# One float32r product of 96 stacked rows for the attention densities, its block-diagonal side spread by GpSimd

## The chip, the cores and the metric

One Trainium2 chip, one core. The time is device microseconds (us) of the whole program; three runs of the kernel before took 1362.43, 1370.24 and 1375.29 us (median 1370.24). PE is TensorE, DVE is VectorE, ACT is ScalarE, POOL is GpSimd, SP is SyncE.

## The reference

64 clips of audio features go through a patch embedding with a layer norm (64 tokens of 256 values a clip), one layer of attention with 16 heads of 16 values, and a mixture of four experts of which each token uses two. What the change touches is the denominator of the hyperbolic distance in the attention:

```python
q_norm_sq = jnp.sum(q * q, axis=-1, keepdims=True)
k_norm_sq = jnp.sum(k * k, axis=-1)[:, :, None, :]
qk = jnp.einsum('bhnd,bhmd->bhnm', q, k)
diff_sq = jnp.maximum(q_norm_sq + k_norm_sq - 2.0 * qk, 0.0)
denom = jnp.maximum((1.0 - CURV * q_norm_sq) * (1.0 - CURV * k_norm_sq), 1e-06)
cosh_arg = jnp.maximum(1.0 + 2.0 * CURV * diff_sq / denom, 1.0)
distance = jnp.where(cosh_arg > 1.0, jnp.arccosh(jnp.maximum(cosh_arg, 1.0 + 1e-12)), 0.0)
attn = jax.nn.softmax(-distance, axis=-1)
```

For each head and clip, `denom` is an outer product: a value per key times a value per query.

## The kernel before

The program has two phases. The attention phase (`attention_phase`) works on 16 pairs of tiles; a tile is 128 tokens, that is two clips, and a pair has tiles u = 0 and 1. The mixture phase (`mixture_phase`) follows, 19 blocks of 512 rows; the change leaves it as it is.

The attention phase is software pipelined by hand. `walk` calls `step(i, ...)` on every engine for i = -1 to 17. A step does the front part (embedding, layer norm, projections, transposes: `f = i + 1`) of one pair, the attention part (`a = i`) of the pair before, the back part (values, output projection, router: `b = i - 1`) of the one before that, and the scatter of the routed rows (`route`) of another. Steps -1 to 3 and 14 on are written out; steps 4 to 13 run in a hardware loop, two a turn, where the values that semaphores are compared with stand in registers. There is no planner: on each engine the order of the instructions is the order in the code, and every dependence is a semaphore. I count a step from one addition of the embedding bias on DVE (L564) to the next.

The parts that the change and the prediction touch, in the order of a step:

- DVE, first part: the bias (L564) and statistics, the normalised attention output (L529, L539), the layer norm of the embedding (yg L582, h L586), the gates, the densities' lower bound (`den`, L507), `hn` (L598), the residual (L605), `dsum` = distances + densities for tile 0 (L513), `xrow` (L616), `den` and `dsum` for tile 1. The two inputs of `dsum` are in SBUF.
- ACT takes the square roots of `dist` and `dsum` (`roots`, L774 and L775), and POOL adds them (L928), one instruction of 128 x 1024 a tile, once after each `dsum`.
- DVE, second part, for each tile u of the front pair: values out of PSUM (L627), the norms (`nrm`, a reduction of ACT's squares, L633, and a scale, L637), the norms into `aug` (L643, L644), and 1 - norm with signs, masked by clip, as `xb` (keys, L645) and `yb` (queries, L647). `aug_ready` counts all four of these, and PE waits for it before it transposes `aug` (L441) and makes the query side (L448).
- DVE, third part: the router's ranks (L652 to L686), the probabilities of tile 0 (`probabilities`, L520), two copies of `tk` (L694, L698), then the density operands out of PSUM: `xT` (64 rows x 2 x 128, L704) and `ybd` (64 rows x 1024, L706), which multiplies the 64 x 64 folded query values with a head mask so that each head has its own 64 columns. Then the probabilities of tile 1.
- PE, order in a step: embedding (L349), attention times values (L366), distances of tile 0 (L319), density of tile 0 second half (L327), transposes (L382), density first half, output projection (L391), distances of tile 1, transposes of `hn` (L400), both densities of tile 1, projections (L333, L337), transposes of `xrow` (L421), projections, router (L430), then L441 and L448 for tile 0 and tile 1, transposes of `xb` and folds of `yb` (L454, L456), the router's prefix sums (L464, L465).
- The density product (L327) is `xT[:, u, :]` (64 x 128, stationary) times half of `ybd` (64 x 512, moving), in float32. The 64 rows are tile, clip and head: `xb[:, u, u]` holds tile u's values, the other tile's rows are zero. Four such products a pair. DVE bounds them from below with 1e-6 (L507).
- POOL, order in a step: slots of the routed rows (L891 to L914, fourteen tiny operations in a chain), four indirect DMAs (L922, which wait for the gates), the two additions (L928).

## Time and profile before

| | us |
|---|---|
| median of three runs | 1370.24 |
| lowest, highest run | 1362.43, 1375.29 |
| span of the profiled execution | 1358.7 |
| PE busy (all phases) | 1218.1 |
| DVE busy | 870.3 |
| POOL busy | 364.6 |
| the loop's ten steps in the profiled execution | 365.47 |

The span goes from the first to the last instruction of one profiled execution; it is 3.7 us below the lowest run, 11.5 us below the median. The page divides it into 40 slices of 34 us; the attention phase fills the first 17 or so, and the rest is the mixture phase. The row PEclk there is TensorE's clock as it was granted, in tenths of full speed (2.4 GHz). In answers by time, a line gives the start, the time that the group took, engine, line, operation, tiles and shapes; in brackets stands how long the engine was idle before it and what ended that.

### The profile page before, as it was taken

Reading aid. Unit: us, or ns where it says so; the run is one execution under the profiler, and the core shown is the slowest. Engines: PE = TensorE matmul, PEld = TensorE weight load, DVE = VectorE, ACT = ScalarE, POOL = GpSimd, SP = SyncE. Lnnn points to the kernel's source line nnn. Section 1 sums busy time; section 2 is a strip of 40 time slices with the busy share of each in tenths; the row PEclk is TensorE's granted clock in tenths of the full one; section 3 lists DMA queues with packets and bytes.
Section 4 is the critical chain, followed back from the end, with each engine's and each line's share of the span. In section 5 each row is a group of like instructions: output and inputs, shape, how many; then the busy total and the mean of one; then the engine's idle time right before and its main releaser. Section 6 shows DMA issues by size and latency. Waiting matters only on the chain.

```text
span 1358.7 us, 23282 instructions
## 1 busy us (share of the span) xinstructions
PE 1218.1 (90%) x6712; PEld 1019.5 (75%) x6712; DVE 870.3 (64%) x2078; ACT 709.0 (52%) x1250; POOL 364.6 (27%) x513
## 2 busy tenths in 40 slices
PE   5999999999999999854999999999999999999995
PEld 4677777777777777643888888888888888888884
DVE  6799977888787877644655545655555555565541
ACT  3666666666666555433544544544444444455441
POOL 0124433433333434331012222222111222222222
PEclk9899977889788888756999999999999999999998
DMA  2001101111111110036444444434334444443311
GB/s 82 9 24 43 54 24 40 39 39 39 39 39 39 39 39 33 32 136 214 122 114 112 117 114 124 107 102 110 111 101 123 112 112 112 124 113 96 89 28 20
DMA packets 81704, 107.60 MB, mean 79 GB/s; under 512 B 8704, under 2 KB 55424, under 8 KB 81664
## 3 DMA queue, kind: packets, MB, share of 16 engines
q1 hardware_dynamic: 67648, 88.49, 21.0%
q0 software_dynamic: 14016, 18.62, 7.5%
q8 instruction: 20, 0.33, 0.1%
q14 instruction: 20, 0.16, 0.0%
HBM read 76.29 MB, written 26.59 MB: 76 GB/s over the span
## 4 chain that ended last, share of the span: by engine, by line
PE 25%; DMA 11%; POOL 7%; issue 5%; DVE 2%; ACT 2%; SPq 1%; POOLq 0%; DVEq 0%; ACTq 0%
PE PB L1062 16%; PE PB L1078 7%; POOL result L1241 6%; DMA result<-oy,tok 6%; DMA xg<-rows 5%; PE PB L1048 2%; DVE oy L1189 1%; DVE hid L1198 1%; ACT hh L1099 1%; ACT act L1139 1%; SPq L126 1%; POOL tok L1228 0%; POOL gsel L1229 0%; POOLq L1244 0%; DVEq L86 0%
## 5 line engine op out<-in xcount | busy, mean ns | idle before, releaser
L1241 POOL DMA_INDIRECT result<-oy,tok x76 | 133.7, 1759 | 508.9 <-DVE oy L1189 466.3
L1062 PE MATMUL PB<-xh,wah 128*128 128x512 f32 x608 | 244.3, 402 | 2.1 <-DVE xl L1102 2.1
L1062 PE MATMUL PB<-xl,wah 128*128 128x512 f32 x608 | 241.5, 397 | 0.0
L1062 PE MATMUL PB<-xh,wal 128*128 128x512 f32 x608 | 239.3, 394 | 0.0
L1198 DVE TENSOR_TENSOR hid<-PB,act 128x512 f32<-128x512 f32 x152 | 105.2, 692 | 209.3 <-ACT act L1139 169.8
L1099 ACT ACTIVATE hh<-hid 128x512 fp32r<-128x512 f32 x152 | 96.0, 631 | 227.3 <-DVE hid L1198 227.3
L1102 DVE TENSOR_TENSOR hl<-hid,hh 128x512 fp32r<-128x512 f32 x152 | 105.3, 693 | 111.3 <-ACT hh L1099 111.3
L1078 PE MATMUL PB<-wbl,hh 128*128 128x256 f32 x608 | 172.0, 283 | 0.0
L1078 PE MATMUL PB<-wbh,hl 128*128 128x256 f32 x608 | 172.0, 283 | 0.0
L1078 PE MATMUL PB<-wbh,hh 128*128 128x256 f32 x608 | 171.3, 282 | 0.0
L1139 ACT ACTIVATE act<-PB 128x512 f32<-128x512 f32 x152 | 90.8, 597 | 139.0 <-PE PB L1062 139.0
L1062 PEld LDWEIGHTS PB<-xh,wal 128*128 128x128 f32 x608 | 116.2, 191 | 25.8
L1062 PEld LDWEIGHTS PB<-xh,wah 128*128 128x128 f32 x608 | 117.6, 193 | 23.0 <-ACT wah L1099 2.5
L1062 PEld LDWEIGHTS PB<-xl,wah 128*128 128x128 f32 x608 | 117.2, 193 | 18.8
L1078 PEld LDWEIGHTS PB<-wbh,hh 128*128 128x128 f32 x608 | 116.1, 191 | 5.9
L1078 PEld LDWEIGHTS PB<-wbl,hh 128*128 128x128 f32 x608 | 116.1, 191 | 5.8
L928 POOL TENSOR_TENSOR dist<-dist,dsum 128x1024 f32<-128x1024 f32 x32 | 78.4, 2450 | 152.9 <-ACT dsum L775 152.9
L1078 PEld LDWEIGHTS PB<-wbh,hl 128*128 128x128 f32 x608 | 116.1, 191 | 0.0
L1102 DVE TENSOR_TENSOR wal<-wa,wah 128x512 fp32r<-128x512 f32 x152 | 103.7, 684 | 11.3 <-ACT wah L1099 11.1
L1099 ACT ACTIVATE wah<-wa 128x512 fp32r<-128x512 f32 x152 | 94.1, 620 | 1.7 <-DMA wa<-in_w 1.6
L448 PE MATMUL PS<-K,aug 128*128 128x64 f32 x512 | 87.5, 346 | 0.0
L448 PEld LDWEIGHTS PS<-K,aug 128*128 128x128 f32 x512 | 86.8, 264 | 0.0
(166 smaller groups left out, 2167.0 us busy)
## 6 DMA issues: line engine op xcount, KB each, us to landing
wa<-in_w SPq DMA_DIRECT2D x152, 256.0 KB, 2.8
wb<-in_w SPq DMA_DIRECT2D x152, 128.0 KB, 2.8
xg<-rows SPq DMA_DIRECT2D x19, 528.0 KB, 3.8
pt<-in_patches SPq DMA_DIRECT2D x16, 256.0 KB, 3.2
held<-h SPq DMA_DIRECT2D x16, 256.0 KB, 2.6
result<-x SPq DMA_DIRECT2D x16, 256.0 KB, 2.3
rows<-pad SPq DMA_DIRECT2D x5, 528.0 KB, 3.7
result<-oy,tok POOLq DMA_INDIRECT x76, 4.3
```

Of the source, the lines that this page charges most:

```text
L126: r = sp.value_load(self.table[0:1, bass.ds(i + BLOCKS, 1)], min_val=0, max_val=EXPERTS * REGION)
L448: mm = pe.matmul(DB[u][:, m * 64:(m + 1) * 64], aug[:, u, 0, 2 * m:2 * m + 2, :, :].rearrange("p a b c -> p (a b c)"), k("fold"), start=Tr ...
L928: pool.tensor_tensor(dist[:, u, :], dist[:, u, :], dsum[:, u, :], ALU.add)\
L1048: mm = pe.transpose(PS[:, T + c, r * 128:(r + 1) * 128], xg[:, r, c * 128:(c + 1) * 128], ident[:, :])
L1062: mm = pe.matmul(PS[:, bank + c % 2, :], a[:, c, w, m, :], b[:, m, :], start=(m == 0 and t == 0), stop=(m == KC - 1 and t == 2))
L1078: mm = pe.matmul(PS[:, O + r // 2, (r % 2) * DM:(r % 2 + 1) * DM], a[:, c % 4, r * 128:(r + 1) * 128], b[:, c, :], start=(c == 0 and t == ...
L1099: act.activation(dst, src, ACT.Copy).then_inc(S[ready], 1)
L1102: dve.tensor_tensor(dst, src, hi.bitcast(F32), ALU.subtract).then_inc(S[ready], 1)
L1139: act.activation(act1[:, c % 2, :], PS[:, H1 + c % 2, :], ACT.Silu).then_inc(S["act1_ready"], 1)
L1189: dve.tensor_scalar(oy[:, r, :], PS[:, O + 1, (r - 2) * DM:(r - 1) * DM], gate[:, r:r + 1], None, ALU.mult).then_inc(S["oy_dve"], 1)
L1198: dve.tensor_tensor(hid[:, c % 2, :], PS[:, H3 + c % 2, :], act1[:, c % 2, :], ALU.mult)\
L1241: pool.indirect_dma_start(out[:, :], bass.IndirectOffsetOnAxis(ap=tok[:, t, :], axis=0), oy[:, t, :], None, compute_op=ALU.add).then_inc(S ...
```

## The change

The keys' and queries' values are computed as before (now into `xy`), but each is then split into a high part, rounded to float32r, and a low part, the rest: a copy that writes each high part twice, and a subtraction that writes both low parts. The stack `xys` has six parts of 32 columns: low, high, high of the keys, high, high, low of the queries. After the transposes 96 rows lie one below the other, so that one float32r product sums low x high + high x high + high x low. Each tile has its own stack of 32 rows three times, so no rows are shared between tiles. `xT` has 96 rows in float32r; `yT` (96 x 2 x 64) is a copy of the folded queries out of PSUM by DVE, in place of the masked `ybd`. GpSimd makes `ybd` out of `yT` in SBUF, one instruction of 96 x 1024 for each tile (`spread`), at the end of its step, after the two additions. PE waits for `ybd` before the densities; before the values of tile 1 it waits for `yT` in its place. `aug_ready` counts two instead of four.

```diff
--- before.py
+++ after.py
@@ -176,13 +176,14 @@
         sq = sb("sq", [128, 2, 2 * DM])
         nrm = sb("nrm", [128, 2, 2, HEADS])
         aug = sb("aug", [128, 2, 2, HEADS, 2, R])
-        xb = sb("xb", [128, 2, 2, 2, HEADS])
-        yb = sb("yb", [128, 2, 2, HEADS])
+        xy = sb("xy", [128, 2, 2, 2 * HEADS])
+        xys = sb("xys", [128, 2, 6, 2 * HEADS], F32R)
         v = [sb(f"v{s}", [128, 2, 8, 2, 2, VW]) for s in range(2)]
         tk = sb("tk", [128, 2, 8, 128])
         tq = sb("tq", [128, 2, 8, 2, 64])
-        xT = sb("xT", [64, 2, 128])
-        ybd = sb("ybd", [64, HEADS * 64])
+        xT = sb("xT", [96, 2, 128], F32R)
+        yT = sb("yT", [96, 2, 64])
+        ybd = sb("ybd", [96, 2, HEADS * 64], F32R)
 
         dist = sb("dist", [128, 2, 1024])
         den = sb("den", [128, 2, 1024])
@@ -250,7 +251,7 @@
 
         names = """const_in pt_in e_done y_ready st1_ready mv1_ready sd1_ready rs1_ready yg_ready h_ready held_in
             st2_ready mv2_ready sd2_ready rs2_ready hn_ready ht_done hnT_ready qk_done v_done sq_ready data_ready
-            v_ready nrm_ready nq_ready aug_ready tk_done tka_ready tkb_ready tq_done tq_ready xy_done xt_ready ybd_ready
+            v_ready nrm_ready nq_ready aug_ready xyf_ready xyh_ready xyl_ready tk_done tka_ready tkb_ready tq_done tq_ready xy_done xt_ready yt_ready ybd_ready
             d_done p_done dist_ready den_ready dsum_ready ra_ready rb_ready c_ready ln_ready e_ready w_ready
             av_done rden_ready an_ready at_done at_ready wo_done x2_ready st3_ready mv3_ready sd3_ready rs3_ready
             xn_ready xnt_done xnT_ready lg_done lg_ready gt_ready ge_ready rk_ready mask_ready lm_ready ex_ready
@@ -324,7 +325,8 @@
 
                 if u == 1:
                     wait(pe, S["den_ready"], 4 * a + 2 - g)
-                pe.matmul(PB[g][:, :], xT[:, u, :], ybd[:, g * 512:(g + 1) * 512],
+                    wait(pe, S["ybd_ready"], 2 * a + 2)
+                pe.matmul(PB[g][:, :], xT[:, u, :], ybd[:, u, g * 512:(g + 1) * 512],
                           start=True, stop=True).then_inc(S["p_done"], 1)
 
             def project(u):
@@ -360,7 +362,7 @@
                         wait(pe, S["w_ready"], 2 * b + u + 1)
                         if u == 1:
                             wait(pe, S["xt_ready"], i + 1 if att else PAIRS)
-                            wait(pe, S["ybd_ready"], i + 1 if att else PAIRS)
+                            wait(pe, S["yt_ready"], i + 1 if att else PAIRS)
                         for j in range(8):
                             bank = PS[:, 1 + 2 * u + j // 4, (j % 4) * 4 * VW:(j % 4 + 1) * 4 * VW]
                             mm = pe.matmul(bank, prob[:, u, j * 128:(j + 1) * 128],
@@ -371,7 +373,7 @@
                     wait(pe, S["tq_ready"], 4 * a + 4)
                     distances(a, 0)
                     wait(pe, S["xt_ready"], a + 1)
-                    wait(pe, S["ybd_ready"], a + 1)
+                    wait(pe, S["ybd_ready"], 2 * a + 1)
                     wait(pe, S["px_ready"], i - 1)
                     densities(a, 0, 1)
                 if back:
@@ -407,7 +409,7 @@
                     wait(pe, S["hnT_ready"], f + 1)
                     if isinstance(i, int) and i < 0:
                         pe.wait_ge(S["const_in"], 16 * 4)
-                        pe.wait_ge(S["init_ready"], 6)
+                        pe.wait_ge(S["init_ready"], 5)
                     if back:
                         wait(pe, S["x2_ready"], i)
                     project(0)
@@ -433,7 +435,7 @@
                 if front:
                     for u in range(2):
 
-                        wait(pe, S["aug_ready"], 4 * (2 * f + u + 1))
+                        wait(pe, S["aug_ready"], 2 * (2 * f + u + 1))
                         wait(pe, S["data_ready"], 2 * (2 * f + u + 1))
                         wait(pe, S["sq_ready"], 2 * f + u + 1)
                         wait(pe, S["v_ready"], 4 * f + 2 * u + 2)
@@ -450,10 +452,13 @@
                                            k("fold"), start=True, stop=True)
                         mm.then_inc(S["tq_done"], 1)
                     wait_apart(pe, S["passed_pe"], S["den_ready"], 4 * a + 4 if att else 0)
-                    for u in range(2):
-                        pe.transpose(P0[0:64, u * 128:(u + 1) * 128], xb[:, u, :, :, :].rearrange("p a b c -> p (a b c)"),
-                                     k("ident"))
-                        mm = pe.matmul(P0[32 * u:32 * u + 32, 256:320], yb[:, u, :, :].rearrange("p a b -> p (a b)"),
+                    pe.wait_ge(S["xyh_ready"], 2 * (f + 1))
+                    pe.wait_ge(S["xyl_ready"], 2 * (f + 1))
+                    for u in range(2):
+                        pe.transpose(P0[0:96, u * 128:(u + 1) * 128],
+                                     xys[:, u, 0:3, :].rearrange("p a b -> p (a b)").bitcast(F32), k("ident"))
+                        mm = pe.matmul(P0[0:96, 256 + u * 64:320 + u * 64],
+                                       xys[:, u, 3:6, :].rearrange("p a b -> p (a b)").bitcast(F32),
                                        k("fold"), start=True, stop=True)
                     mm.then_inc(S["xy_done"], 1)
                 if back:
@@ -471,7 +476,6 @@
             for s in range(2):
                 dve.memset(v[s][:, :, :, :, :, :], 0.0).then_inc(S["zero_ready"], 1)
             dve.memset(tq[:, :, :, :, :], 0.0).then_inc(S["zero_ready"], 1)
-            dve.memset(xb[:, :, :, :, :], 0.0).then_inc(S["init_ready"], 1)
             dve.wait_ge(S["zero_ready"], 4)
 
             for c in range(2):
@@ -568,7 +572,7 @@
 
                     dve.wait_ge(S["const_in"], 16 * 4)
                     dve.tensor_scalar(wqkv[:, :, 0:DM], wqkv[:, :, 0:DM], -2.0, None, ALU.mult).then_inc(S["init_ready"], 1)
-                    dve.wait_ge(S["init_ready"], 6)
+                    dve.wait_ge(S["init_ready"], 5)
                 if back:
                     normalise(b, 0)
                     normalise(b, 1)
@@ -628,8 +632,6 @@
                                             PS[own, 2 * u + 1, 0:DM].rearrange("p (j g e) -> p j g e", j=8, g=2))\
                                .then_inc(S["v_ready"], 1)
                         dve.wait_ge(S["sq_ready"], 2 * f + u + 1)
-                        if u == 0:
-                            wait(dve, S["xy_done"], f)
                         dve.tensor_reduce(nrm[:, u, :, :].rearrange("p a b -> p (a b)"),
                                           sq[:, u, :].rearrange("p (a e) -> p a e", e=HD), AX.X, ALU.add)\
                            .then_inc(S["nrm_ready"], 1)
@@ -642,10 +644,19 @@
                         neg = k("negclip").unsqueeze(1).to_broadcast([128, HEADS, 2])
                         dve.tensor_tensor(aug[:, u, 0, :, :, HD], nq, clip, ALU.mult).then_inc(S["aug_ready"], 1)
                         dve.tensor_tensor(aug[:, u, 1, :, :, HD + 1], nk, clip, ALU.mult).then_inc(S["aug_ready"], 1)
-                        dve.scalar_tensor_tensor(out=xb[:, u, u, :, :].rearrange("p c h -> p h c"), in0=nk, scalar=1.0,
-                                                 in1=neg, op0=ALU.subtract, op1=ALU.mult).then_inc(S["aug_ready"], 1)
-                        dve.scalar_tensor_tensor(out=yb[:, u, :, :].rearrange("p c h -> p h c"), in0=nq, scalar=1.0,
-                                                 in1=neg, op0=ALU.subtract, op1=ALU.mult).then_inc(S["aug_ready"], 1)
+                        dve.scalar_tensor_tensor(out=xy[:, u, 0, :].rearrange("p (c h) -> p h c", c=2), in0=nk, scalar=1.0,
+                                                 in1=neg, op0=ALU.subtract, op1=ALU.mult).then_inc(S["xyf_ready"], 1)
+                        dve.scalar_tensor_tensor(out=xy[:, u, 1, :].rearrange("p (c h) -> p h c", c=2), in0=nq, scalar=1.0,
+                                                 in1=neg, op0=ALU.subtract, op1=ALU.mult).then_inc(S["xyf_ready"], 1)
+                        if u == 0:
+                            wait(dve, S["xy_done"], f)
+                        dve.wait_ge(S["xyf_ready"], 4 * f + 2 * u + 2)
+                        dve.tensor_copy(xys[:, u, 1:5, :].rearrange("p (s d) n -> p s d n", s=2),
+                                        xy[:, u, :, :].unsqueeze(2).to_broadcast([128, 2, 2, 2 * HEADS]))\
+                            .then_inc(S["xyh_ready"], 1)
+                        dve.wait_ge(S["xyh_ready"], 2 * f + u + 1)
+                        dve.tensor_tensor(xys[:, u, 0:6:5, :], xy[:, u, :, :], xys[:, u, 1:5:3, :].bitcast(F32),
+                                          ALU.subtract).then_inc(S["xyl_ready"], 1)
                 if back:
 
                     dve.wait_ge(S["lg_done"], i)
@@ -701,12 +712,11 @@
                     dve.wait_ge(S["xy_done"], f + 1)
                     if att:
                         dve.wait_ge(S["p_done"], 4 * a + 4)
-                    dve.tensor_copy(xT[:, :, :], P0[0:64, 0:256].rearrange("p (u n) -> p u n", u=2))\
+                    dve.tensor_copy(xT[:, :, :], P0[0:96, 0:256].rearrange("p (u n) -> p u n", u=2))\
                        .then_inc(S["xt_ready"], 1)
-                    dve.tensor_tensor(ybd[:, :].rearrange("p (h q) -> p h q", h=HEADS),
-                                      P0[0:64, 256:320].unsqueeze(1).to_broadcast([64, HEADS, 64]),
-                                      K[0:64, C["head"][0]:C["head"][1]].unsqueeze(2).to_broadcast([64, HEADS, 64]),
-                                      ALU.mult).then_inc(S["ybd_ready"], 1)
+                    wait(dve, S["ybd_ready"], 2 * f)
+                    dve.tensor_copy(yT[:, :, :], P0[0:96, 256:384].rearrange("p (u n) -> p u n", u=2))\
+                       .then_inc(S["yt_ready"], 1)
                 if att:
                     probabilities(a, 1)
             walk(dve, step)
@@ -877,6 +887,18 @@
             pool.wait_ge(S["padzero_ready"], 3)
             pool.tensor_copy(pad[:, :, DM + 4:DM + 5], k("dump").unsqueeze(2)).then_inc(S["pad_ready"], 1)
 
+            def spread(f):
+                pool.wait_ge(S["yt_ready"], f + 1)
+                for u in range(2):
+                    if u == 0:
+                        wait(pool, S["p_done"], 4 * f - 2)
+                    else:
+                        wait(pool, S["p_done"], 4 * f)
+                    pool.tensor_tensor(ybd[:, u, :].rearrange("p (h q) -> p h q", h=HEADS),
+                                       yT[:, u, :].unsqueeze(1).to_broadcast([96, HEADS, 64]),
+                                       K[0:96, C["head"][0]:C["head"][1]].unsqueeze(2).to_broadcast([96, HEADS, 64]),
+                                       ALU.mult).then_inc(S["ybd_ready"], 1)
+
             def step(i, par, front, att, back, route):
                 f, a, b = i + 1, i, i - 1
                 if route:
@@ -927,6 +949,8 @@
                         pool.wait_ge(S["rb_ready"], 2 * a + u + 1)
                         pool.tensor_tensor(dist[:, u, :], dist[:, u, :], dsum[:, u, :], ALU.add)\
                             .then_inc(S["c_ready"], 1)
+                if front:
+                    spread(f)
             walk(pool, step)
 
 
```

## Rows read from the trace of the kernel before

**Rows 1.** The page's first lines: busy times, granted clock in 40 slices.

```profile
PE 1218.1 (90%) x6712; PEld 1019.5 (75%) x6712; DVE 870.3 (64%) x2078; ACT 709.0 (52%) x1250; POOL 364.6 (27%) x513
...
PEclk9899977889788888756999999999999999999998
```

**Rows 2.** Windows: stretch, length, busy (instructions) of PE, PEld, DVE, ACT, POOL; clock, DMA.

```profile
125.58:156.04 30.46, 29.42 (x183) 22.69 (x183) 27.72 (x85) 22.20 (x36) 13.63 (x22) 1.00 0.14 45
156.04:521.51 365.47, 346.60 (x1823) 276.00 (x1822) 294.32 (x841) 225.98 (x354) 136.66 (x228) 0.85 0.11 37
300.67:333.63 32.96, 31.08 (x185) 24.56 (x183) 29.36 (x85) 21.03 (x34) 12.24 (x20) 0.95 0.12 40
371.15:408.79 37.64, 35.76 (x185) 28.42 (x184) 29.44 (x84) 22.43 (x35) 13.66 (x23) 0.82 0.11 35
393.64:408.66 15.02, 15.01 (x68) 13.46 (x69) 8.63 (x27) 11.64 (x17) 5.91 (x12) 0.55 0.00 0
```

**Rows 3.** PE by time: ahead of the loop, then a loop step; float32 products show twice.

```profile
149.25 1.09 PE L441 MATMUL PS<-K,aug 128*128 128x128 f32 x8 [0.46 <-DVE yb L647]
...
323.11 1.94 PE L441 MATMUL PS<-K,aug 128*128 128x128 f32 x8 [1.88 <-DVE yb L647]
...
338.65 1.12 PE L327 MATMUL PS<-ybd,xT 64*128 64x512 f32 x2
```

**Rows 4.** The chain that ended last, in the mixture phase: twelve float32r products of 512 columns.

```profile
648.92 2.75 PE PB L1062 x12
```

**Rows 5.** DVE by time, the same loop step.

```profile
306.00 0.88 DVE L582 SCALAR_TENSOR_TENSOR yg<-y,mv,vec 128x256 f32<-128x256 f32 x2
...
317.19 3.32 DVE L513 TENSOR_TENSOR dsum<-dist,den 128x1024 f32<-128x1024 f32 x1
...
322.57 0.20 DVE L647 SCALAR_TENSOR_TENSOR yb<-nrm,K 128x32 f32<-128x32 f32 x1
322.81 0.88 DVE L627 COPY v<-PS 64x256 f32<-64x256 f32 x2
324.48 0.69 DVE L633 TENSOR_REDUCE nrm<-sq 128x32 f32<-128x512 f32 x1 [0.80 <-ACT sq L781]
...
331.03 0.42 DVE L704 COPY xT<-PS 64x256 f32<-64x256 f32 x1 [0.53 <-PE PS L456]
331.37 1.21 DVE L706 TENSOR_TENSOR ybd<-PS,K 64x1024 f32<-64x1024 f32 x1
```

**Rows 6.** POOL by time, the same loop step.

```profile
309.24 1.03 POOL L922 DMA_INDIRECT rows<-xrow,ihi  x1 [5.37 <-DVE xrow L554]
...
317.07 2.35 POOL L928 TENSOR_TENSOR dist<-dist,dsum 128x1024 f32<-128x1024 f32 x1 [2.97 <-ACT dsum L775]
322.69 2.35 POOL L928 TENSOR_TENSOR dist<-dist,dsum 128x1024 f32<-128x1024 f32 x1 [3.27 <-ACT dsum L775]
...
333.76 0.20 POOL L894 TENSOR_TENSOR slot<-px,base 128x4 f32<-128x4 f32 x1 [4.41 <-ACT px L867]
```

**Rows 7.** DVE by time, a step ahead of the loop.

```profile
141.83 1.23 DVE L513 TENSOR_TENSOR dsum<-dist,den 128x1024 f32<-128x1024 f32 x1
...
144.59 0.72 DVE L637 TENSOR_SCALAR nrm<-nrm 128x16 f32<-128x16 f32 x1
...
145.66 0.21 DVE L647 SCALAR_TENSOR_TENSOR yb<-nrm,K 128x32 f32<-128x32 f32 x1
145.89 0.88 DVE L627 COPY v<-PS 64x256 f32<-64x256 f32 x2
147.74 0.69 DVE L633 TENSOR_REDUCE nrm<-sq 128x32 f32<-128x512 f32 x1 [0.97 <-ACT sq L781]
```

**Rows 8.** POOL by time, the same step ahead of the loop.

```profile
141.87 3.40 POOL L928 TENSOR_TENSOR dist<-dist,dsum 128x1024 f32<-128x1024 f32 x1 [2.95 <-ACT dsum L775]
145.95 2.36 POOL L928 TENSOR_TENSOR dist<-dist,dsum 128x1024 f32<-128x1024 f32 x1 [0.67 <-ACT dsum L775]
```

**Rows 9.** PE, then DVE by time, a loop step in which the clock fell for longer.

```profile
397.63 1.91 PE L441 MATMUL PS<-K,aug 128*128 128x128 f32 x8
...
396.06 0.21 DVE L644 TENSOR_TENSOR aug<-nrm,K 128x32 f32<-128x32 f32 x1
...
404.16 0.42 DVE L704 COPY xT<-PS 64x256 f32<-64x256 f32 x1 [3.13 <-PE PS L456]
```

## The prediction, on record before the result was known

> **What bounds the kernel now.** I read the page's head first [rows 1]. PE is busy 90% of the span, which invites the conclusion that cheaper products pay; but busy time on PE is an average over two phases, and the change touches only the attention phase, so the answer has to come from one of its steps. I then cut that phase into steps with windows [rows 2]: a step ahead of the loop takes 30.46 us, the loop's ten steps take 365.47 us together (36.55 on average), one of the shorter is 32.96 and one of the longer 37.64 us. The granted clock is 1.00, 0.95 and 0.82 in these. Last I read each engine by time in such steps.
>
> In a loop step PE does not run through: it sits idle for 1.88 us before the transposes of `aug` (L441), waiting for DVE [rows 3]. In that step DVE itself has hardly a gap: 0.80 us for ACT's squares and 0.53 us for PE's transposes of `xb` and `yb` [rows 5]. So the cycle is: DVE from L564 through its first part up to `aug` of tile 0, about 22 us without a wait on a density; then PE from L441 to the embedding; then DVE again. The clock falls to half in that stretch of PE, right behind the idle 1.88 us: over the 15.02 us from L441 to the end of L349 it was 0.55 [rows 2]. That is what makes 37.6 us out of 33.
>
> One stall matters for everything below. `dsum` of tile 1 took 3.32 us in the loop step; the same instruction took 1.23 us ahead of the loop [rows 5, 7]. POOL's addition ran from 317.07 to 319.42 and DVE's instruction was issued at 317.19: it stood still until POOL was done, then took its own 1.2 us. Ahead of the loop DVE was first, by 0.04 us, and POOL's addition took 3.40 us instead of 2.35 [rows 7, 8]. The two exclude each other for a whole instruction, and whoever comes second waits. Even the tiny scale L637, with one operand in SBUF, took 0.72 us while POOL was adding [rows 7]. The copies L627 out of PSUM and the reduction L633 are not held up by POOL's second addition, which covers them [rows 5, 6].
>
> **The change part by part.** The four products of a pair: each shows 1.12 us in two records [rows 3]; a float32r product of 512 columns takes 2.75 / 12 = 0.23 us [rows 4]. PE is freed of 4 x 0.89 = 3.6 us a step, 57 us in 16. Where does it go? All four lie between the values and the projections. Behind them PE waits for `hn`, for `xrow` and the last `den`, and at L441 for `aug`, all of them DVE's, and DVE in that part waits for no product. The freed time turns into more idle time ahead of those waits; I count 0.
>
> DVE loses the spread of `ybd`: 1.21 us, 1.13 from start to start. It gains the copy `yT`, half the columns of `xT`'s 0.42 us [rows 5], about 0.3 us. `aug_ready` is reached two instructions earlier, 0.2 us for PE.
>
> DVE gains for each tile a copy of 128 elements and a subtraction of 64, each behind a wait for its predecessor. The nearest rows are L637 (0.2 us start to start) and L647 (0.20 us) [rows 5]: 0.45 us for the two together, between 0.4 and 0.8.
>
> The subtraction has both inputs in SBUF, as `dsum` has. For tile 0 it is issued about 0.3 us behind L647's start, at 322.9; POOL's second addition runs from 322.69 to 325.04 [rows 5, 6]. That order is fixed, because both hang on the end of `dsum` of tile 1: DVE's way to `yb` and ACT's two roots. Ahead of the loop the addition runs from 145.95 to 148.31 and the subtraction would be issued at 146.1 [rows 7, 8]. So it waits out POOL in every step, some 2.1 us, and everything behind it on DVE is queued: the values of tile 1 (L627) start at 325.3 and not at 322.81; the 0.80 us for ACT's squares swallow a part, and L633 of tile 1 starts at 326.2 instead of 324.48. That is +1.7 us; ahead of the loop 149.45 instead of 147.74, again +1.7.
>
> POOL gains two instructions of 96 x 1024. The nearest row is its addition of 128 x 1024 at 2.35 us [rows 6]; at worst somewhat more for the patterns, so 4.7 us a step. They start when `yT` and the probabilities behind it are done, about 333.0, and end by 337.7; the first product starts at 338.65 and needs only the first of them, 335.3 [rows 3]. Cover: 3.3 us of values and distances on PE; without it each microsecond would be paid 15 times. PE's new waits come late: the values of tile 1 wait for `yT` instead of `ybd`, which is sooner, and the transposes of the stacks wait for tile 1's subtraction, which is done while PE is still at `aug`: it comes 0.7 us behind `aug` of tile 1, and PE then has L441 (1.09 us) and L448 to do [rows 3]. The slots' fourteen operations (L894 at 333.76 now) move to about 337.7 and end near 342; the scatter's DMAs, due at 309.24 + 32.96 = 342.2, start at most a little late and have 3 us before the next addition [rows 6].
>
> But the slots' operations now run beside yg and h (L582, two inputs in SBUF, from 306.00, that is 338.96 a step later) [rows 5]. Each of POOL's lasts 0.20 us; four such DVE instructions can each wait up to that. Bounds 0 and 0.8 us a step; I take 0.3, since only part of them meets one. The Trainium skill, SBUF — State Buffer, section Who interferes with whom, says that a VectorE instruction with two SBUF inputs contends with a GpSimd instruction that reads SBUF; by it alone these meetings are certain, and the sum would go to the upper bound, 7 us more. No row here shows yg beside POOL.
>
> **The sum.** On DVE: +1.7 + 0.45 (tile 1) - 1.13 + 0.3 = +1.3 us. Five steps written out, all DVE's: +6.5. Loop steps like that of 32.96 us: the 0.53 us before `xT` take a part, `aug` another 0.2: +0.6. In the longer ones DVE has 3.13 us to spare before `xT`; there the extra shows through `aug` of tile 1 alone: ready at 396.27 + 1.7 = 398.0 against 397.63, +0.4, less 0.2, so +0.2 [rows 9]. The loop's average of 36.55 lies at 77% of the way from 32.96 to 37.64, as with eight long steps and two short: 8 x 0.2 + 2 x 0.6 = 2.8. yg and h: 15 x 0.3 = 4.5. Together 13.8 us, rounded to 14. The profiled execution has a span of 1358.7 us; it lies below all three runs by 3.7 us at least, so my sum takes it as one of the faster, and the same terms hold for the median: 1370.24 + 14 = **1384 us**.
>
> **The rivals.** (1) The clock falls in more steps: the wait for `aug` of tile 1, 0.46 us ahead of the loop as read by time, grows to some 2.2 us, more than the 1.88 us behind which it fell in the loop [rows 3]. Each of five steps at 30.46 could pay 37.64 - 32.96 = 4.7 us: 14 + 20, some 1404 us. Against it: most of what PE does after it is covered by DVE, so half is likelier. It decides from the point where that idle time alone brings the clock down.
> (2) The clock falls less, or for less long, because every PE stretch shifts against what came before. If half the long steps became short, 4 x 4.7 = 19 us come back: 1365 us, no difference; with nearly all of them, 1348 us, faster. For it: in the profiled loop steps of both kinds stand side by side at the same idle time, so small shifts do decide.
> (3) PE is the bound after all: 57 us less, 1313 us plus DVE's few. Against it: the 1.88 us.
> (4) The spread is late. The Trainium skill, GPSIMD Engine Reference, section Engine selection, advises VectorE for elementwise products, since GpSimd takes about twice as long. As a mechanism of this kernel: 4.7 us in place of 1.13 on the way to the first product, 15 x 3.5 = 53 us, some 1420 us. The rows give it 3.3 us of cover, so it is unlikely.
> (5) DVE's subtraction gets in first, or half of my terms are too high: 1370 to 1378 us.
>
> **How the numbers follow.** Chances: the forecast 0.42 (1378 to 1392), (1) 0.13, (2) 0.25, of which 0.10 is faster, (3) 0.04, (4) 0.03, (5) 0.13. One per cent, about what a measurement can tell from no change, is 13.7 us. My forecast lies on that bound: 0.27 of its 0.42 counts as slower. Slower: 0.27 + 0.13 + 0.03 = 0.43. Faster: 0.10 + 0.04 = 0.14. The rest, 0.43, is the same. The range 1356 to 1402 leaves out (3), (4), the faster part of (2) and a part of (1); the bounds of the small terms (0.4 to 0.8, 0 to 0.8 us a step) lie within.
>
> **What would show it.** The product L327 as one record near 0.23 us. The subtraction of tile 0 at about 2.3 us against 0.2 for tile 1, in each step; L627 of tile 1 some 2.5 us later behind L647. `dsum` of tile 1 still at 3.32 us in the loop. POOL's spread at 2.35 us, the first ending 3 us before L327. PE idle before L400, L421 and both L441. It would be wrong if the subtraction is short for both tiles, if a step falls below 30 us, or if the clock's share in the loop moves from 0.85.

## The result and the profile after

The changed kernel takes 1423.26 us (median of four runs, 1420.35 to 1429.48) against 1369.48 us before (1362.43 to 1375.29): 1.042 times as long, with an interval of 1.036 to 1.048 (the quotient of the two medians is 1.039). Ratios with an interval leave out executions of a slower state, one of e8's at 1491 us among them, and need not equal the quotient of two medians. The profiled execution has a span of 1418.2 us, 59.5 us more than before. The forecast was 1384 us, its range ended at 1402; the sign was right, the size (14 us for 54) was a quarter.

The first lines of the page after:

```profile
span 1418.2 us, 23307 instructions
...
PE 1241.4 (88%) x6648; PEld 1084.1 (76%) x6648; DVE 901.0 (64%) x2141; ACT 708.1 (50%) x1250; POOL 417.5 (29%) x545
...
PEclk9999777777666777865799999999999999999998
```

PE has 64 matmul records fewer, one for each density product, and is busy for 23 us more all the same. The clock line goes with that: mostly 6 and 7 where [rows 1] have 7, 8 and 9.

Windows after: a step ahead of the loop, the loop's ten steps, then, inside one loop step, from the transposes of `aug` to the end of the embedding, and from there to the first density product (columns as in [rows 2]).

```profile
96.81:131.15 34.34, 29.56 (x181) 25.18 (x179) 30.01 (x89) 22.10 (x35) 17.29 (x25) 0.90 0.12 39
166.13:575.99 409.86, 375.07 (x1781) 330.66 (x1781) 315.80 (x880) 223.29 (x350) 162.86 (x241) 0.71 0.10 33
396.37:411.97 15.60, 15.52 (x68) 14.62 (x68) 11.06 (x32) 12.04 (x17) 5.89 (x3) 0.51 0.00 0
411.97:421.29 9.32, 9.32 (x49) 9.32 (x48) 5.46 (x20) 0.29 (x1) 4.08 (x17) 0.53 0.00 0
```

The loop's ten steps grew from 365.47 to 409.86 us [rows 2]: 44.4 of the 59.5 us. The written-out step went from 30.5 to 34.3. The clock's mean over the loop fell from 0.85 to 0.71; as it is either 1.2 or 2.4 GHz, 58% of the loop is now at half speed, 24 of a step's 41 us, where it was 30%, 11 of 36.5. The stretch from `aug` to the embedding was at half speed before too (0.55 [rows 2]). New is the next one: before, the values and distances behind the embedding ran at full speed,

```profile
408.66:415.92 7.26, 7.26 (x55) 6.17 (x55) 6.48 (x23) 1.61 (x4) 1.07 (x6) 1.00 0.00 0
```

and now they run at 0.53 (last line of the windows after).

DVE by time, one loop step (CAST is the split's copy, L658 its subtraction):

```profile
374.33 0.54 DVE L533 RECIPROCAL rden<-PS 64x16 f32<-64x16 f32 x2 [1.23 <-PE PS L368]
...
377.74 0.54 DVE L533 RECIPROCAL rden<-PS 64x16 f32<-64x16 f32 x2 [1.82 <-PE PS L368]
...
390.86 3.32 DVE L517 TENSOR_TENSOR dsum<-dist,den 128x1024 f32<-128x1024 f32 x1
...
396.24 0.20 DVE L649 SCALAR_TENSOR_TENSOR xy<-nrm,K 128x32 f32<-128x32 f32 x1
396.48 2.31 DVE L654 CAST xys<-xy 128x128 fp32r<-128x128 f32 x1
398.83 0.23 DVE L658 TENSOR_TENSOR xys<-xy,xys 128x64 fp32r<-128x64 f32 x1
399.08 0.88 DVE L631 COPY v<-PS 64x256 f32<-64x256 f32 x2
...
401.48 0.23 DVE L654 CAST xys<-xy 128x128 fp32r<-128x128 f32 x1
```

POOL by time, the same step:

```profile
390.74 2.36 POOL L950 TENSOR_TENSOR dist<-dist,dsum 128x1024 f32<-128x1024 f32 x1 [2.95 <-ACT dsum L785]
396.36 2.35 POOL L950 TENSOR_TENSOR dist<-dist,dsum 128x1024 f32<-128x1024 f32 x1 [3.27 <-ACT dsum L785]
408.42 4.58 POOL L897 TENSOR_TENSOR ybd<-yT,K 96x1024 fp32r<-96x1024 f32 x2 [9.71 <-DVE yT L718]
```

Tile 0's split stands still until POOL's addition ends at 398.71, as forecast; but it is the copy that waits, not the subtraction behind it, and tile 1's copy takes 0.23 us. The Trainium skill, SBUF — State Buffer, section Who interferes with whom, says that a copy or cast can enter a mode that uses the port pair shared with GpSimd, and that whoever issues first keeps the pair for its whole instruction; 2.31 against 0.23 us agrees. The two waits of DVE for the attention's values (1.23 and 1.82 us, L533) did not exist in the loop before. PE's matmuls on `prob` (L368) come late at half speed: 6.93 us here, 3.68 at full speed in e7 below.

PE by time, the same step and the next:

```profile
380.32 0.48 PE L329 MATMUL PS<-ybd,xT 96*128 96x512 f32 x1
380.63 0.60 PE L384 MATMUL PS<-K,an 128*128 128x128 f32 x4
...
390.90 0.63 PE L423 MATMUL PS<-K,xrow 128*128 128x128 f32 x4 [0.86 <-DVE den L511]
...
396.37 1.61 PE L443 MATMUL PS<-K,aug 128*128 128x128 f32 x8 [1.48 <-DVE aug L646]
...
408.21 3.76 PE L351 MATMUL PS<-wtok,pt 128*128 128x256 f32 x8
411.76 6.93 PE L368 MATMUL PS<-v,prob 128*128 128x68 f32 x32
418.49 3.05 PE L320 MATMUL PS<-tq,tk 128*128 128x128 f32 x16
```

The product is about as cheap as forecast, 0.31 us from start to start for 0.23. The freed time bought nothing: PE's idle time in a step rose from 1.88 us (35.76 busy of 37.64 [rows 2]) to 3.43 (37.66 of 41.09), 0.86 us ahead of `xrow` among them. Between 396.4 and 421 PE has hardly any idle time (15.52 busy of 15.60 us, 9.32 of 9.32); it is slow, not waiting. It hardly waits for `aug` of tile 1 either: its work on tile 0 ended at 401.30, and L443 of tile 1 began at 401.37.

Ahead of the loop it does wait for `aug` of tile 1, and there the clock had been at full speed before (1.00 for 30.46 us [rows 2]):

```profile
122.25 1.09 PE L443 MATMUL PS<-K,aug 128*128 128x128 f32 x8 [2.34 <-DVE aug L646]
```

That wait was 0.46 us before [rows 3]. The clock falls behind it, the step's mean is 0.90, and the step takes 3.9 us more.

### The profile page after: what moved, and what is told of

Its sections match the earlier page's. It is cut to its first block, busy times and chain, and to the rows that moved or that the text cites. A ratio compares the mean times of both kernels' runs of the same rounds, so it can differ in the third digit from the quotient of the medians.

```text
span 1418.2 us, 23307 instructions
## 1 busy us (share of the span) xinstructions
PE 1241.4 (88%) x6648; PEld 1084.1 (76%) x6648; DVE 901.0 (64%) x2141; ACT 708.1 (50%) x1250; POOL 417.5 (29%) x545
## 4 chain that ended last, share of the span: by engine, by line
PE 22%; DMA 11%; POOL 7%; issue 6%; DVE 3%; ACT 2%; SPq 1%; POOLq 0%; DVEq 0%; ACTq 0%
PE PB L1086 14%; PE PB L1102 6%; POOL result L1265 6%; DMA result<-oy,tok 6%; DMA xg<-rows 5%; PE PB L1072 2%; DVE oy L1213 1%; DVE hid L1222 1%; ACT hh L1123 1%; ACT act L1163 1%; SPq L126 1%; DMA wa<-in_w 0%; POOL tok L1252 0%; POOL gsel L1253 0%; SPq L137 0%
## 5 line engine op out<-in xcount | busy, mean ns | idle before, releaser
L897 POOL TENSOR_TENSOR ybd<-yT,K 96x1024 fp32r<-96x1024 f32 x32 | 73.0, 2299 | 166.1 <-DVE yT L718 166.1
L368 PEld LDWEIGHTS PS<-v,prob 128*128 128x128 f32 x512 | 100.6, 301 | 6.3 <-issue 3.7
L368 PE MATMUL PS<-v,prob 128*128 128x68 f32 x512 | 99.4, 385 | 3.8 <-DVE prob L524 3.8
```

The source lines that it names most:

```text
L368: mm = pe.matmul(bank, prob[:, u, j * 128:(j + 1) * 128], v[1 - par][:, u, j, :, :, :].rearrange("p a b c -> p (a b c)"), start=True, stop ...
L897: pool.tensor_tensor(ybd[:, u, :].rearrange("p (h q) -> p h q", h=HEADS), yT[:, u, :].unsqueeze(1).to_broadcast([96, HEADS, 64]), K[0:96, ...
```

## The experiments

Every kernel was timed beside the kernel before on the same chip; the groups (e1 to e4, e5 to e8, e9 to e12) ran on different chips. Theory A is the stall and the clock that follows; theory B is the idle time that shorter products leave on PE. "Loop" is the ten steps of the hardware loop in the profiled execution.

| run | median us | before us | ratio (interval) | loop us | clock in the loop |
|---|---|---|---|---|---|
| before | 1369.48 | | | 365.5 | 0.85 |
| after | 1423.26 | 1369.48 | 1.042 (1.036 to 1.048) | 409.9 | 0.71 |
| e1 split late | 1340.76 | 1366.57 | 0.983 (0.978 to 0.988) | 339.5 | 0.90 |
| e2 copy alone | 1387.63 | 1366.57 | 1.014 (1.007 to 1.020) | 379.8 | 0.83 |
| e3 float32 product | 1420.68 | 1366.57 | 1.039 (1.032 to 1.046) | 400.5 | 0.75 |
| e4 one pass alone | 1361.80 | 1366.57 | 0.997 (0.992 to 1.002) | 370.3 | 0.83 |
| e5 late, spread on DVE | 1357.87 | 1364.48 | 0.998 (0.994 to 1.001) | 358.2 | 0.86 |
| e6 late, float32 | 1350.09 | 1364.48 | 0.989 (0.985 to 0.992) | 347.0 | 0.89 |
| e7 after, filler | 1337.94 | 1364.48 | 0.982 (0.975 to 0.989) | 337.0 | 1.00 |
| e8 before, order | 1341.50 | 1364.48 | 0.984 (0.976 to 0.993) | 337.2 | 0.96 |
| e9 late, filler | 1326.92 | 1373.45 | 0.966 | 325.6 | 0.98 |
| e10 before, filler | 1316.47 | 1373.45 | 0.959 | 323.1 | 1.00 |
| e11 late, row split | 1347.45 | 1373.45 | 0.981 | 341.7 | 0.94 |
| e12 copy late | 1370.18 | 1373.45 | 0.998 | 371.6 | 0.83 |

The ratios of e9 to e12 are those of the medians and have no interval; the kernel before ran between 1344 and 1379 us in that group, six of its seven runs at 1366 us or more.

**e1: the same work, later.** The copy and the subtraction of tile 0 go behind the norms of tile 1; nothing else changes.

```diff
+                    for u in range(2):
                         if u == 0:
                             wait(dve, S["xy_done"], f)
                         dve.wait_ge(S["xyf_ready"], 4 * f + 2 * u + 2)
```

> The changed kernel with one edit: the copy and the subtraction of tile 0 are issued behind the norms of tile 1, when GpSimd's second addition has ended, instead of beside it. Theory A (the copy of tile 0 stands 2.1 us behind GpSimd's addition, and what this does to the clock in the steps is the loss): the copy takes 0.23 us in every step, steps ahead of the loop fall from 33 to 35 back to about 30.2 us, loop steps from 41.0 to 37.6 or less, and the median comes to 1365 to 1378 us. Rival B (the shorter density products leave TensorE idle and that lowers the clock): it stays within 10 us of 1423.

It came to 1340.76 us: 82 us less than the changed kernel, and 1.7% less than the kernel before. DVE by time in a loop step of e1:

```profile
386.97 0.22 DVE L655 CAST xys<-xy 128x128 fp32r<-128x128 f32 x1
387.22 0.22 DVE L659 TENSOR_TENSOR xys<-xy,xys 128x64 fp32r<-128x64 f32 x1
387.36 0.22 DVE L655 CAST xys<-xy 128x128 fp32r<-128x128 f32 x1
387.62 0.22 DVE L659 TENSOR_TENSOR xys<-xy,xys 128x64 fp32r<-128x64 f32 x1
```

No stall is left. Where the split stands decides the sign of the whole change; B falls. The gain was larger than A had said (1365 to 1378). PE still waits 1.48 us for `aug` of tile 0 in most of e1's loop steps, as in the changed kernel, yet the loop's mean clock is 0.90 and not 0.71: that wait alone does not tell how long the clock stays down.

**e2 and e12: the stall without the change.** A copy of zeros of the same shape in the kernel before, behind `yb` of tile 0 (e2), or of tile 1 (e12). The edit of e2, without the setting up of its tiles:

```diff
+                        if u == 0:
+                            dve.wait_ge(S["aug_ready"], 4 * (2 * f + u + 1))
+                            dve.tensor_copy(zd[:, :], zs[:, :]).then_inc(S["zz_ready"], 1)
```

> The kernel before with one VectorE copy of 128x128, SBUF to SBUF, of a tile of zeros added for tile 0 behind yb, where the changed kernel has its copy; the copy's result is used by nothing. Theory A: the copy takes 2.3 us, loop steps come to about 41 us, the steps ahead of the loop to 33 or more, and the median to 1405 to 1425 us. Rival B: only the copy's own time shows, under 0.3 us a step, 1370 to 1375 us. If the stall shows but the clock does not follow, 1380 to 1390 us.

> The control of e2: the same copy of zeros in the kernel before, but behind yb of tile 1, where GpSimd is idle. It takes 0.22 us and the median stays within 5 us of the kernel before. If e2's loss came from one more instruction and not from the stall, it shows 15 to 20 us here too.

The copy of e2 by its line:

```profile
L655 DVE CAST zd<-zs x16: 227/2310/2318, 27.1 to 563.7; 128x128 fp32r<-128x128 f32 x16
```

It takes 2.31 us in the median and costs 1.4%, about 19 us; the same copy in e12 takes 0.23 us and cannot be told from nothing. So the stall does cost by itself, but not the 41 us a step that A had promised: e2's loop has 38.0 us a step. Its 1387.63 us lie in the branch that the expectation kept for a stall that the clock does not follow (1380 to 1390), and the profiles agree: the loops of e2 and e12 differ by 8.2 us at the same mean clock, 0.83. In the kernel before, then, the stall alone shows as lost time without a lower mean clock. This is read from one execution of each, and e2's was the fastest of its four (1378.16 us).

**e3, e4 and e6: the product.** The product in float32 over 96 rows in the changed kernel (e3) and in e1 (e6), and the product in one pass in the kernel before (e4, operands rounded, not split). The edit of e3 and e6:

```diff
-                pe.matmul(PB[g][:, :], xT[:, u, :], ybd[:, u, g * 512:(g + 1) * 512],
+                pe.matmul(PB[g][:, :], xT[:, u, :].bitcast(F32), ybd[:, u, g * 512:(g + 1) * 512].bitcast(F32),
```

> The changed kernel with the density product in float32 again, over the same 96 rows: TensorE gets back its 3.6 us of work a step, the rest is as changed. Theory A: 1413 to 1428 us, loop steps stay at 41 us. Rival B: the clock comes back and with it most of the loss, 1365 to 1385 us.

> The kernel before with the density product in float32r over its 64 rows, its operands rounded and not split: only the shorter products of the change, none of its work on VectorE and GpSimd. Theory A: 1360 to 1376 us, loop steps near 37.6 or shorter, as before. Rival B: the clock falls for longer, 1400 us or more.

> The kernel of e1 with the density product in float32 over 96 rows. If VectorE sets the step there too, the four longer products are hidden: 1336 to 1350 us. If the shorter product earned e1's gain, 1360 us or more.

3.6 us more of PE's work a step bring the changed kernel back by nothing (ratios 1.039 and 1.042, intervals overlap), and 3.6 us less earn the kernel before nothing that can be told (0.992 to 1.002). In e1 the shorter product may be worth 0.6% (0.983 against 0.989); the intervals overlap, and e6's 1350.09 us lie at the edge of the 1336 to 1350 expected. Work added in a busy part of the step does not hold the clock up: the profiled executions of e3 and of the changed kernel have 0.862 and 0.863 as a whole. e3's loop is at 0.75 for 0.71, but a written-out step of it took 41.0 us at 0.71.

**e5: what GpSimd's share is worth.** e1 with the spread as two multiplications on DVE out of PSUM; PE's waits count both of them, and `spread` is gone from GpSimd. The main part of the edit, with shapes cut (`...`):

```diff
-                    dve.tensor_copy(yT[:, :, :], P0[0:96, 256:384].rearrange("p (u n) -> p u n", u=2))
+                    for u in range(2):
+                        dve.tensor_tensor(ybd[:, u, :]..., P0[0:96, 256 + u * 64:320 + u * 64]..., K[0:96, ...]..., ALU.mult)
```

> The kernel of e1 (tile 0's copy and subtraction late) with the spread back on VectorE: two multiplications of 96x1024 out of PSUM in place of the yT copy, GpSimd free of it. Where VectorE sets the step, this adds 2 x 1.13 - 0.3 = 2.0 us a step, 30 us in all: 1360 to 1378 us. If GpSimd's spread costs VectorE as much in waits as it saves, it stays at 1341 us.

1357.87 us (1360 to 1378 were expected), 0.998 of before against e1's 0.983: the move to GpSimd earns about 1.5%, 20 us of the 30 that I had reckoned, against two multiplications of 96 rows on DVE. The kernel before has only one of 64 rows (1.21 us [rows 5]), and what the move would earn there was not tried.

**e7: useless work that makes the changed kernel faster.** PE multiplies the identity by projection weights where it would wait for `aug`; nobody reads the result.

```diff
+                        if att:
+                            wait(pe, S["dist_ready"], 4 * a + 3 + u)
+                            for n in (512, 512 if u else 256):
+                                pe.matmul(DB[u][:, 0:n], k("ident"), wqkv[:, 0, 0:n], start=True, stop=True)
                         wait(pe, S["aug_ready"], 2 * (2 * f + u + 1))
```

> The changed kernel with float32 products that nobody reads (identity times projection weights, 768 columns ahead of aug of tile 0, 1024 ahead of aug of tile 1) put where TensorE waits for aug. The stall of the copy stays. If the stall costs mostly through the clock that falls behind TensorE's idle time, the copy still takes 2.3 us, the clock share in the loop goes from 0.7 to over 0.9, loop steps come to 34 to 35 us and the median to 1345 to 1370 us. If the stall itself is the loss, it stays above 1415 us.

The loop's window, the copy's line and PE by time in e7:

```profile
159.80:496.76 336.96, 297.69 (x1862) 234.68 (x1861) 313.85 (x881) 223.19 (x351) 176.06 (x241) 1.00 0.12 40
```

```profile
L657 DVE CAST xys<-xy x32: 226/228/2431, 27.4 to 524.1; 128x128 fp32r<-128x128 f32 x32
```

```profile
382.48 1.54 PE L440 MATMUL PS<-wqkv,K 128*128 128x512 f32 x4
384.10 1.09 PE L446 MATMUL PS<-K,aug 128*128 128x128 f32 x8
385.02 1.90 PE L453 MATMUL PS<-K,aug 128*128 128x64 f32 x16
386.75 1.94 PE L440 MATMUL PS<-wqkv,K 128*128 128x512 f32 x4
...
394.48 3.68 PE L368 MATMUL PS<-v,prob 128*128 128x68 f32 x32
```

The stall is still there (2.43 us at most, tile 0's), and the clock is at full speed through the whole loop. The changed kernel gets rid of 85 us of its 1423, more than expected (1345 to 1370). The values take 3.68 us and not 6.93. So the time that the clock costs the changed kernel comes back with the stall in place. How much of it is the change's own doing takes e9 and e10 as well, since the kernel before has a falling clock too.

**e9 and e10: the clock held, with e1 and with the kernel before.** Only the part ahead of tile 0 (768 columns).

```diff
+                        if att and u == 0:
+                            wait(pe, S["dist_ready"], 4 * a + 3)
+                            for n in (512, 256):
+                                pe.matmul(D0[:, 0:n], k("ident"), wqkv[:, 0, 0:n], start=True, stop=True)
```

> The kernel of e1 with the unread products (768 columns, ahead of aug of tile 0 only). If the clock that falls behind TensorE's wait is what makes loop steps longer, it stays at full speed in the loop, the steps come to 32 to 32.5 us (33.7 of e7 less the 1.3 us that the stall costs VectorE), and the median to 1315 to 1330 us. If it falls at the other waits instead, 1335 to 1345 us.

> The kernel before with the same unread products ahead of aug of tile 0. It tells what the clock costs the kernel before: with it at full speed in the loop the steps come from 36.5 to 33.0 us, 1325 to 1335 us; held against e7 (1338, the whole change with the clock held) and e9 it gives the change's own worth without the clock: e7 slower by 5 to 10 us, e9 faster by 5 to 15 us. If the clock is not the reason, 1365 us or more.

e10's loop:

```profile
155.54:478.65 323.11, 312.64 (x1864) 235.09 (x1863) 292.89 (x841) 223.18 (x350) 126.42 (x220) 1.00 0.12 41
```

e10 is the fastest kernel of the study: 1316.47 us (1313.77 to 1322.26, all below the lowest of the kernel before in that group), about 4% less than the kernel before by the medians, and 3.5% to 4% below its medians in the other groups; 1325 to 1335 us were expected. Holding the clock is worth 57 us to the kernel before, and 85 to the changed one. It also gives the change's worth with the clock held in the loop: e7 is 21.5 us slower than e10 (its filler ahead of tile 1 is in that), where 5 to 10 were expected. e9, without the stall, was expected to be faster than e10 by 5 to 15 us and is 10.5 us slower by the medians. In the profiled executions the two differ by 4.3 us only, 2.5 of them in the loop; where the rest of the 10.5 goes is not shown.

Taken together: the change costs 54 us as it stands and 21.5 with the clock held, the second filler included, so some 32 us of it go through the clock (in the loop, 30 of 44). These are differences between groups, and no finer than a few us. Moving the split gains 82 us with the clock free (the changed kernel to e1), and 11 with it held (e7 to e9, the second filler included).

**e8 and e11: the older stall.** `dsum` of tile 1 ahead of `xrow` in the kernel before (e8), or between its two tiles in e1 (e11), so that it comes before POOL's first addition. The edit of e8; the same two lines go out behind `xrow`:

```diff
                 if att:
                     add_density(a, 0)
+                    densities(a, 1)
+                    add_density(a, 1)
                 if back:
                     inverse(sd3, rs3, b, "sd3_ready", "rs3_ready")
```

> The kernel before with one edit on VectorE: den and dsum of tile 1 are issued ahead of xrow, so dsum of tile 1 comes before GpSimd's first addition and not 0.12 us behind it. Theory A: dsum of tile 1 takes 1.2 us in the loop, the 1.9 us in which TensorE waits and the fall of the clock behind it go, loop steps come from 36.5 to 30.5 to 32 us, and the median to 1300 to 1325 us. If the clock falls for another reason, 1345 us (2.1 us a step alone). If xrow is then late for TensorE, up to 1 us a step of it is lost again.

> The kernel of e1 with xrow of tile 1 issued behind dsum of tile 1, no unread products: dsum of tile 1 then starts 0.2 us ahead of GpSimd's first addition and not 0.12 us behind. Expected: dsum at 1.2 us, no long wait of TensorE before aug of tile 0, the wait for xrow below 1.6 us (2.76 in e8), the clock mostly at full speed, loop steps near 31 us, the median 1305 to 1325 us. If the wait for xrow brings the clock down as in e8, 1330 to 1342 us.

Both missed their numbers. PE by time in e8, then DVE in e11:

```profile
384.00 0.66 PE L421 MATMUL PS<-K,xrow 128*128 128x128 f32 x4 [2.76 <-DVE xrow L618]
```

```profile
383.64 1.23 DVE L517 TENSOR_TENSOR dsum<-dist,den 128x1024 f32<-128x1024 f32 x1
384.78 2.43 DVE L547 TENSOR_SCALAR xrow<-x,mv,rs 128x256 f32<-128x256 f32 x1
```

`dsum` takes 1.23 us, as meant, but then `xrow` stands behind POOL (in e11 2.43 us for 0.41), and PE waits for it: 2.76 us in e8, 4.28 in e11. The stall was handed on to the next instruction that reads SBUF. e8 still gains 1.6%, with its loop at 0.96 for 0.85; e11 gains nothing over e1 (0.981 and 0.983).

## Why the prediction was wrong

- **PE's freed time earns nothing:** right as a term. e3, e4 and e6 show at most 0.6%.
- **The split of tile 0 waits out POOL's addition in every step:** right in place, cause and size (2.1 us of waiting forecast, 2.31 us for 0.23 measured), in 15 of the 16 steps, as the first has no addition. Wrong in the instruction: in all but one of them the copy waits already.
- **DVE's sum of +1.3 us a step:** right where the clock is held. The loop of e7 is 13.9 us longer than that of e10, 1.4 us a step, e7's second filler included.
- **The spread is hidden:** right. It takes 1.90 us in the median; the first of a pair, which starts while DVE's probabilities run, takes 2.7. The pair ends at 413.0, and PE needs it at 421.3.
- **yg and h beside POOL's small operations, +0.3 us:** did not happen in the changed kernel: POOL's chain was done by 376.4, and yg began at 379.7, behind DVE's waits for the values. In e7, without these long waits, they do meet, and there it is POOL that pays: four of its operations take 0.27 to 0.35 us for 0.20, yg 0.52 us at most for 0.48. The upper bound of 0.8 us a step on DVE was reached in neither.
- **The failed step is "in the longer ones ... +0.2":** it kept the clock's course of the kernel before and shifted only DVE's numbers in it, by way of `aug` of tile 1. The loop steps grew by 4.4 us, not by 0.2 to 0.6, and PE hardly waited for `aug` of tile 1 (0.07 us). The clock stayed at half speed through the embedding, the values and the distances, for 24 us of a step and not 11, and DVE waits 3.05 us a step for the values, in a part that I had read as having hardly a gap. Why the clock came back only then is open: PE had hardly a gap in this stretch in either kernel. The prediction named the clock's share in the loop moving from 0.85 as a sign that it would be wrong, and it moved to 0.71.
- **The five written-out steps at +1.3 us each:** too low as well, for the reason of rival (1). Its wait for `aug` of tile 1 came out at 2.34 us (2.2 forecast), the clock fell behind it, and the step shown takes 3.9 us more (4.7 priced; five of those are 23.4 us, not the 20 of its sum). It had the right mechanism, but 44 of the 59.5 us are the loop's. I had priced a clock that falls or does not, and not one that stays down longer.
- **Rival (4)** named some 1420 us, and 1423 was measured. That is luck: its late spread did not happen.

That e2, with the stall alone, loses 19 us and the whole change 54 is not taken apart further: tile 1's split, the missing spread and `yT` shift the same stretches of PE, and no run moves one of these alone. e7 and e10 show that more than half of the 54 goes through the clock.

## What to carry to other kernels

Where PE's clock moves between its two levels, a step has no fixed length to which a few tenths can be added: before pricing an edit, hold the clock up with unread matmuls in PE's waits and see what is left. That costs one edit. Here it made the kernel before 4% faster; the changed kernel with it was 2% faster than the kernel before without it, but still 21.5 us slower than the kernel before with it, so that gain is the filler's and not the change's. And where something is queued behind it, keep a VectorE copy, scale or two-operand instruction on SBUF out of the shadow of a long GpSimd instruction: a copy of 0.23 us was enough, and reordering handed the stall to the next such instruction.

## What the runs showed of the hardware

- The clock fell behind waits of PE of 1.48 us (the changed kernel's loop), 1.88 (before), 2.34 (the changed kernel's written-out steps), 2.76 (e8) and 4.28 (e11). The length of the wait alone does not tell: e9's clock also fell behind one of 0.96 and one of 1.15 us, e7's stood at full speed behind all of its loop's, up to 1.25, and e1's stayed at 1.00 for the next 6 us behind one of 1.47 (at 284.05).
- Being busy did not bring it back at once. In the changed kernel PE ran with hardly a gap from 396.4 to 421.3 us of the trace, at 0.51 and 0.53. Before, the clock was back at 408.66, at the end of the embedding's products of 256 columns [rows 2]; in the changed kernel it ran through the same kinds of products, the embedding's among them, and was back only while the distances ran. No run here tells what makes the difference.
- POOL's multiplication with both inputs broadcast took 1.90 us for 96x1024; the addition of two full tiles of 128x1024 took 2.35. Which of partitions, types and patterns makes the difference was not tried.
- Two VectorE instructions with a single SBUF tensor as input waited for GpSimd as well: the copy (2.31 us for 0.23) and the scale of `xrow` (2.43 for 0.41, e11). The reduction L633 and the copies L627 out of PSUM were not held up by an addition that covered them [rows 5, 6].
